# A message-passing kernel: its placement of edges rebuilt, its first node tables built between counting groups

## The edit

- The 125-long rows of keys, which TensorE spread over the partitions in every step, are flipped once by 16 matmuls, written to a DRAM tensor `edge_keys`, and fetched from there to all partitions by one DMA for two steps, in two buffers with a semaphore each. The ranking reads them in 16 bits from SBUF, no longer in 32 bits from PSUM.
- Streams go in pairs through TensorE: four flips and four counts a step with one weight load for both, and four look-ups, no longer eight of each. The flip and the count of step i + 1 are issued in step i.
- VectorE ranks the streams of step i + 1 between the short dependent operations of step i; one of these is gone. The ring of slots has 8 places, not 4, and GpSimd waits for the scatters of four steps ago itself.
- `load_edges(1)` moves from ScalarE's queue, ahead of the counting, to the sync engine's queue, behind the barrier; `load_edges(0)` moves behind the counting.
- The 19 steps of the first node tables are issued between groups of the counting, one after every third group from group 36 on.

The diff, cut to its core (removed lines are in the listing above):

```diff
+KC = 2
+FIRST_LAID, LAID_GAP = 36, 3
+SR = 8
...
+    REC = nc.dram_tensor("edge_records", (SPILL + (P - EP) * SR * NS, RW), F32)
+    KEYS = nc.dram_tensor("edge_keys", (SC, NS * EP), F16)
...
             LOADS = 23
...
+                ])
+                if name == "tensor":
+                    e.wait_ge(order, count[0])
+                    for c in range(2):
+                        for s in range(NS):
+                            last = e.matmul(bank(2 + 2 * c + s // 4)[0:SC // 2, (s % 4) * EP:(s % 4 + 1) * EP],
+                                            key_16[:, s * SC + c * SC // 2:s * SC + (c + 1) * SC // 2], ident_h[:, :], start=True, stop=True)
+                    last.then_inc(s_hpe, 1)
+                if name == "scalar":
+                    e.wait_ge(s_hpe, 1)
+                    for c in range(2):
+                        for h in range(2):
+                            last = e.copy(keys_t[:, c, h * 4 * EP:(h + 1) * 4 * EP], bank(2 + 2 * c + h)[0:SC // 2, 0:4 * EP])
+                    last.then_inc(s_kept, 1)
+                    e.wait_ge(s_kept, 1)
+                    for c in range(2):
+                        e.dma_start(KEYS[c * SC // 2:(c + 1) * SC // 2, :], keys_t[:, c, :]).then_inc(s_kept, 16)
+                serial([
...
                 groups = ET // HG
+                laid = first_table_steps()
+                def lay_tables(g):
+                    if g == FIRST_LAID and name in ("vector", "scalar"):
+                        e.wait_ge(s_init, 16 * LOADS)
+                        e.wait_ge(k_row, 3)
+                        e.wait_ge(k_taken, 16 * NB)
+                    if g >= FIRST_LAID and (g - FIRST_LAID) % LAID_GAP == 0 and (g - FIRST_LAID) // LAID_GAP < len(laid):
+                        serial([laid[(g - FIRST_LAID) // LAID_GAP]])
...
+                    e.wait_ge(s_hpe, groups + 1)
+                else:
+                    for g in range(groups):
+                        lay_tables(g)
+                if name == "scalar":
+                    load_edges(0)
                 if name == "tensor":
                     for g in range(groups):
                         e.wait_ge(s_hdve, g + 3)
...
+                for s in range(1, NS):
+                    steps.append(v(lambda e, s=s: e.tensor_tensor(earlier[:, s, :], earlier[:, s - 1, :], hist[:, s - 1, :], ALU.add)))
+                for s in range(2):
+                    rows = slice(64 * s, 64 * s + NB)
+                    steps.append(v(lambda e, s=s, rows=rows: e.tensor_copy(base[rows, :, s, 0, :], earlier[:, s::2, :])))
...
+                found_ps, bsT = bank(0, 2), bank(2)[:, 0:4 * EP]
+                hist_ps = lambda i: bank(3 + i % 2)[:, 0:8 * NB].rearrange("p (q s b) -> p q s b", q=4, s=2)
+                pair_of = lambda hots, i, q: hots[:, i % 2, 2 * q:2 * q + 2, :].rearrange("p s b -> p (s b)")
                 if name == "sync":
...
+                    e.wait_ge(s_kept, 33)
+                    load_edges(1)
+                    for c in range(ITER // KC):
+                        if c >= 2:
+                            e.wait_ge(s_rank, KC * (c - 1))
+                        e.dma_start(key_rows[:, c % 2, :], KEYS[c * KC:(c + 1) * KC, :].rearrange("i e -> (i e)").partition_broadcast(EP)).then_inc(s_keys[c % 2], 16)
+                        if c % 4 == 3 and (c + 5) // 4 < ITER // JB:
+                            load_edges((c + 5) // 4)
                 if name == "tensor":
...
+                    def flip_and_count(i):
                         e.wait_ge(s_hot, i + 1)
...
+                        if i:
+                            e.wait_ge(s_bst, i)
+                        if i >= 2:
+                            e.wait_ge(s_looked, i - 1)
+                        for q in range(4):
+                            sources = pair_of(one_bs, i, q)
+                            e.matmul(bsT[:, q * EP:(q + 1) * EP], sources, ident_16[:, :], start=True, stop=True)
+                            last = multiply_again(hist_ps(i)[:, q, :, :].rearrange("p s b -> p (s b)"), sources, pair_of(one_bd, i, q), start=True, stop=True)
                         last.then_inc(s_flat, 1)
...
                     def find_bases(i):
                         e.wait_ge(s_bst, i + 1)
...
+                        if i:
+                            e.wait_ge(s_looked, i)
+                        for q in range(4):
+                            o = (q // 2) * 512 + (q % 2) * 4 * NB
+                            last = e.matmul(found_ps[0:EP, o:o + 4 * NB], one_bsT[:, i % 2, q * EP:(q + 1) * EP], base[:, q, :, :, :].rearrange("p s a b -> p (s a b)"),
+                                            start=True, stop=True)
                         last.then_inc(s_found, 1)
+                    flip_and_count(0)
                     for i in range(ITER):
...
+                        find_bases(i)
                         mlp_step(i + LEAD, "flip", READY)
                         mlp_step(i + LEAD - 1, "hide", READY)
...
+                        if i + 1 < ITER:
+                            flip_and_count(i + 1)
                         mlp_step(i + LEAD - 2, "multiply", READY)
...
                 if name == "scalar":
+                    def take_sources(i):
+                        e.wait_ge(s_flat, i + 1)
+                        if i >= 2:
+                            e.wait_ge(s_found, i - 1)
+                        e.copy(one_bsT[:, i % 2, :], bsT).then_inc(s_bst, 1)
+                    take_sources(0)
                     for i in range(ITER):
...
                         mlp_step(i + LEAD, "take", READY)
+                        if i + 1 < ITER:
+                            take_sources(i + 1)
                         mlp_step(i + LEAD - 1, "activate", READY)
                         mlp_step(i + LEAD - 2, "assemble", READY)
...
+                        if i >= 2:
+                            e.wait_ge(s_flat, i - 1)
                         bsv = by_stream(bs_16)[:, :, i:i + 1].broadcast_to([EP, NS, NB])
                         bdv = by_stream(bd_16)[:, :, i:i + 1].broadcast_to([EP, NS, NB])
                         e.scalar_tensor_tensor(home[:, i % 2, :], by_stream(bs_16)[:, :, i], float(NB * P), by_stream(bd_16)[:, :, i], ALU.mult, ALU.add)
...
+                        e.tensor_tensor(one_bs[:, i % 2, :, 0:NB], iota49, bsv, ALU.is_equal)
                         e.tensor_tensor(one_bd[:, i % 2], iota49, bdv, ALU.is_equal).then_inc(s_hot, 1)
+                    def rank_stream(i, s):
+                        if s == 0 and i % KC == 0:
+                            e.wait_ge(s_keys[i // KC % 2], 16 * (i // KC // 2 + 1))
+                        o = (i % KC) * NS * EP + s * EP
+                        last = e.scalar_tensor_tensor(junk[:, s * EP:(s + 1) * EP], key_rows[:, i // KC % 2, o:o + EP], key_f[:, s * SC + i:s * SC + i + 1], lower[:, :],
+                                                      ALU.is_equal, ALU.mult, accum_out=rank[:, i % 2, s:s + 1])
+                        if s == NS - 1:
+                            last.then_inc(s_rank, 1)
                     make_hots(0)
+                    make_hots(1)
+                    for s in range(NS):
+                        rank_stream(0, s)
                     for i in range(ITER):
...
+                        e.wait_ge(s_rank, i + 1)
+                        e.wait_ge(s_flat, i + 1)
                         e.wait_ge(s_found, i + 1)
+                        for s in range(2):
+                            spot = base[64 * s:64 * s + NB, :, s, 0, :]
+                            e.tensor_tensor(spot, spot, hist_ps(i)[64 * s:64 * s + NB, :, s, :], ALU.add)
                         e.wait_ge(s_hot, i + 1)
                         for h in range(2):
...
+                            last = e.tensor_tensor(look[:, 4 * h:4 * h + 4, :, :], found_ps[0:EP, h * 512:h * 512 + 8 * NB].rearrange("p (s a b) -> p s a b", s=4, a=2),
+                                                   one_bd[:, i % 2, 4 * h:4 * h + 4, :].unsqueeze(2).broadcast_to([EP, 4, 2, NB]), ALU.mult)
+                        last.then_inc(s_looked, 1)
+                        more = [0]
+                        def rank_more(n):
+                            for s in range(more[0], more[0] + n):
+                                if i + 1 < ITER:
+                                    rank_stream(i + 1, s)
+                            more[0] += n
+                        rank_more(2)
+                        e.wait_ge(s_looked, i + 1)
+                        e.tensor_reduce(found[:, :, :], look[:, :, :, :], AX.X, ALU.add).then_inc(s_load, 1)
+                        rank_more(2)
+                        e.wait_ge(s_load, 4 * i + 1)
+                        e.tensor_tensor(slot_m[:, :], rank[:, i % 2, :], found[:, :, 0], ALU.add).then_inc(s_load, 1)
+                        rank_more(1)
+                        e.wait_ge(s_load, 4 * i + 2)
```

(100 more changed lines are left out.)

42 lines of the change are left out of this document (7 added, 35 removed).

## The computation

```python
h = relu(layernorm(x))
gate = silu(edge_attr @ F1W + F1b) @ F2W + F2b + (emb[z[src]] * (emb[z[dst]] @ adapt)).sum(-1)
agg = segment_sum(gate * h[dst] * (cutoff(distance) * mult[dst]), src)
h = ln(h + agg / segment_sum(mult[dst], src))
for i in range(4):
    q, k = ln(h @ Wq[i])[src], ln(h @ Wk[i])[dst]
    alpha = segment_softmax((q * k).sum(-1) + 0.1 * (edge_attr * q[:, :40]).sum(-1) + logm[dst], src)
    agg = segment_sum(alpha * (h[dst] @ Wm[i]), src)
    h = ln(h + leaky(concat(h, agg) @ Wu[i]))
x = x + h
h = relu(layernorm(x)); x = x + five steps of a normalised spread over the edges
```

## Where the time went without the edit

| what | value |
|---|---|
| median of 3 runs | 8618.45 us (8612.17 to 8630.44) |
| the profiled execution's own time / its span | 8622.21 us / 8620.4 us |
| PE busy (weight loads beside it) | 7219.1 us, 84% (6378.4 us, 74%) |
| VectorE (DVE) busy | 6065.6 us, 70% |
| ScalarE (ACT) busy | 4666.1 us, 54% |
| GpSimd (POOL) busy | 5511.9 us, 64% |
| scatter DMAs of the placement on POOL, L856 | 1600 of 976 ns mean, 1562.1 us busy, 700.8 us idle before them |
| first and last start of a scatter | 338.0 and 2386.4 us |
| from 0 to 345 us | DMA moves about 362 GB/s |
| from 338 to 2386 us | DMA moves 50 to 55 GB/s |

### One profiled run, no edit

The page is one execution under the profiler, slowest core; times in us unless marked ns, Lnnn a source line. Parts: engine busy times, 40 slices in busy tenths (PEclk is TensorE's granted clock), DMA queues, the critical chain, the costliest instruction groups (busy, mean ns, idle before and its releaser), DMA issues. The chain is left out here.

```text
span 8620.4 us, 308193 instructions
## 1 busy us (share of the span) xinstructions
PE 7219.1 (84%) x150556; PEld 6378.4 (74%) x97734; DVE 6065.6 (70%) x15859; ACT 4666.1 (54%) x14834; POOL 5511.9 (64%) x7877
## 2 busy tenths in 40 slices
PE   7577777766578888885999889997999799987998
PEld 7465555555478888884888778886888688877998
DVE  6566666666678888887888778877888688873111
ACT  0222222222167777773888668885888588870000
POOL 2377777777756666663888678884888588870000
PEclk9776778888789999996999799997999699988999
DMA  9511111111167777772777367763777277745565
GB/s 371 223 56 56 50 56 55 52 56 50 44 206 234 230 230 230 230 230 101 234 235 232 106 214 235 232 204 116 233 234 235 85 239 235 237 157 227 244 245 210
DMA packets 690225, 1540.99 MB, mean 179 GB/s; under 512 B 90636, under 2 KB 394132, under 8 KB 684315
## 3 DMA queue, kind: packets, MB, share of 16 engines
q1 hardware_dynamic: 629373, 1438.50, 49.1%
q0 software_dynamic: 52768, 77.90, 2.9%
q10 hardware_dynamic: 6654, 4.72, 0.2%
HBM read 1101.49 MB, written 419.29 MB: 176 GB/s over the span
## 5 line engine op out<-in xcount | busy, mean ns | idle before, releaser
L1839 ACT ACTIVATE vals<-carry_h,weight 128x49 f32<-128x49 f32 x9604 | 2320.5, 326 | 6.4
L856 POOL DMA_INDIRECT edge_records<-rec_space,slot_all x1600 | 1562.1, 976 | 700.8 <-issue 468.0
L414 PE MATMUL psum<-TT,hd_t 128*128 128x97 bf16 x9604 | 1379.4, 208 | 127.2 <-DMA hs_t<-one_hots 122.2
L408 PE MATMUL psum<-TT,hd_t 128*128 128x97 bf16 x19208 | 1443.4, 208 | 0.0
L414 PEld LDWEIGHTS psum<-TT,hd_t 128*128 128x128 fp8e4 x9604 | 938.3, 98 | 427.1 <-issue 137.7
L1884 POOL TENSOR_TENSOR vals<-vals 128x343 f32<-128x343 f32 x1372 | 1074.0, 783 | 92.9
L1879 POOL TENSOR_TENSOR vals<-vals 128x343 f32<-128x343 f32 x1372 | 1042.1, 760 | 4.7 <-ACT vals L1839 4.7
L1744 DVE SCALAR_TENSOR_TENSOR xks<-recs,psum 128x343 f32<-128x343 f32 x1372 | 695.7, 507 | 349.0 <-PE psum L408 340.4
L798 ACT COPY one_bsT<-psum 49x500 f32<-49x500 f32 x400 | 208.2, 569 | 1325.6 <-PE psum L771 1325.6
L408 PE MATMUL psum<-ts,hs_t 128*128 128x49 bf16 x19208 | 921.4, 184 | 0.0
L1716 PE MATMUL psum<-vals,hs 128*128 128x147 bf16 x9604 | 871.5, 234 | 25.5 <-POOL vals L1884 24.8
(11 more groups left out here) (344 smaller groups left out, 16655.8 us busy)
## 6 DMA issues: line engine op xcount, KB each, us to landing
AJ<-adjacency SPq DMA_DIRECT2D x35, 5488.0 KB, 16.7
recs<-attributes SPq DMA_DIRECT2D x196, 686.0 KB, 5.5
hs<-one_hots SPq DMA_DIRECT2D x392, 336.0 KB, 3.1
one_hots<-hots SPq DMA_DIRECT2D x343, 336.0 KB, 4.2
edge_records<-zeros SPq DMA_DIRECT2D x49, 2278.5 KB, 21.5
recs_g<-edge_records SPq DMA_DIRECT2D x343, 325.5 KB, 5.1
recs<-attributes SPq DMA_DIRECT2D x196, 514.5 KB, 3.7
hd_t<-one_hots SPq DMA_DIRECT2D x196, 448.0 KB, 4.7
```

The source lines that it names most:

```text
L408: return e.add_instruction(mybir.InstMatmult(name=nc.get_next_instruction_name(), engine=mybir.EngineType.PE, ldweights=False, start_tenso ...
L414: e.matmul(out, hot, parts[0], start=True, stop=False)
L856: e.indirect_dma_start(REC[:, :], bass.IndirectOffsetOnAxis(ap=slot_all[:, i % 4, s:s + 1], axis=0), rec_rings[:, (i // 2) % 4, s, i % 2, ...
L1839: last = e.activation(vals[:, c, 0, :], carry_h[:, par(back), c, :], ACT.Copy, scale=weight[:, par(back), c:c + 1])
```

## Expected

The prediction took the clearing of the records, then GpSimd's issue of scatters, as the bounds. Savings counted 0 us; the start's + 4.5 + 1.5 + 2.5 + 4 - 3, about + 9 us, gave 8628 us, between 8610 and 8660 us.

## Timing with the edit

The edit cost 0.54% of the run time.

The changed kernel takes 8664.59 us (median of 8 runs, 8662.06 to 8677.03) against 8618.81 us of the kernel before: a ratio of 1.0054 (95% interval 1.0043 to 1.0065), slower by about 46 us. The profiled executions have spans of 8666.7 and 8620.4 us, 46.3 us apart.

What follows compares the result with a forecast made beforehand.

Steps and rivals of the forecast that it cites:

- GpSimd's issue bounds the placement: Placement: 1600 scatters at 1.275 us make 2040 of 2048 us, so cheaper ranks, flips and look-ups save 0 us.
- building tables between counting groups brings nothing: Before the placement: building node tables between counting groups shortens a stretch already waited out behind the clearing, worth 0 us.
- carried unchanged to the end by GpSimd's fixed rate: Placement: the start's delay of about 9 us reaches the kernel's end unchanged, as scatters keep their rate.
- The wider upper side: Range up to 8660 us: 50 MB of key rows fetched beside the scatters may lengthen them.
- The start: Start of placement: key rows and attributes land after the clearing, then ranks, look-up and slots; about 9 us slower.
- the way to the other side: Clearing ends earlier than counted and lighter placement traffic trims scatters 1%, 20 us, giving about 8607 us; faster by over 0.2%: 0.14.

## Afterwards

### Why the prediction was wrong

Forecast was 8628 us, 9 us slower and most likely within 0.2%; it became 46 us slower, outside the range. The main cause is in the placement's scatters on GpSimd: VectorE's ranks (the 125 x 125 comparisons that number equal keys) now read both their tiles from SBUF, and a scatter that starts during one is held. 390 of 1600 scatters take over 0.98 us where 79 did, their sum grows from 1562.1 to 1590.4 us, and the idle time between them stays the same (487 us). Of the 28.3 us more, 24.4 lie on scatters that start at a rank. Moving one of the two operands (the mask) to PSUM in the changed kernel took away all of these and brought 15.6 us back on the whole; 8.6 us came up at the one-hots, the comparisons of 125 x 392 that mark each edge's block and read two SBUF tiles in both kernels. Giving the kernel before two SBUF operands in its ranks (ScalarE copied the keys there), with no other part of the change, cost 65.7 us of scatter time, 23.2 at the ranks and 41.5 at the one-hots. The second cause is the first fetch of the key rows, 16.8 us. Asked for earlier and on a queue with nothing ahead of it, it gave 15.0 us back. With both edits the kernel stood at a ratio of 1.0004 (0.9994 to 1.0014), where the two causes alone would have left 1.0016.

- That GpSimd's issue bounds the placement, so that cheaper ranks and flips bring nothing: right. TensorE was busy 1077 us and no longer 1467 us from 338 to 2386 us, and the gap between scatters stayed at 0.305 us.
- That building tables between counting groups brings nothing: right in the trace. The last step of the preparation ended at 302.8 us, later than the 285.1 us of the kernel before, and the barrier ahead of the placement opened at 316.5 us, after the sync engine had issued the last clearing DMA (304.6 to 310.0 us).
- That the late start is "carried unchanged to the end by GpSimd's fixed rate": this step failed. The rate was taken as fixed from the median, 969 ns, though the mean of the kernel before, 976 ns, and its longest, 1349 ns, already showed held scatters, 11.7 us in all; 76 of its 79 scatters over 0.98 us overlapped the one-hots, which read two SBUF tiles. That the change makes the ranks operations of this kind, from PSUM and SBUF to SBUF and SBUF, was in the diff. The wider upper side was given to the traffic of the key rows. That traffic costs nothing: as many rows of the same size fetched beside the old placement left the mean at 974 ns.
- The start: the mechanism was right, its sum of 9 us was mis-sized, and it was 16.8 us. The rows came 15.8 us after the clearing had landed, where 6 us were counted, because the DMA moved 82 GB/s on average from 331 to 346 us, and not the 398 GB/s of the clearing that was taken for the loads; why it was that slow, no run shows. From the first rank to the first scatter it took 8.5 us, not 6.5, of which 4 were an estimate that no row carried. The clearing ended 6.6 us earlier, not 3.
- That lighter traffic on the engines trims each scatter by 1%, the way to the other side: nothing of the kind; the shortest scatter takes 965 ns in every run.

The Trainium skill, "SBUF — State Buffer", section "Who interferes with whom", says that a VectorE instruction with two SBUF inputs contends with a GpSimd instruction that reads SBUF, and that one with at most one such input, outside the modes that use both ports, does not. The runs agree for a scatter, whose list of slots lies in SBUF: in the kernel before, the scatters that start at a rank average 968 ns with keys from PSUM and 1034 ns with both operands in SBUF. The page also says, in its summary of rules for kernel authors, that the second to issue is blocked until the first is done. The traces agree in this too: a scatter that starts just after a one-hot (0.56 us) takes up to 1.38 us, one that starts 0.40 us after it 0.97 us, and one that starts before it 0.97 us though the whole one-hot runs beside it. The most that a rank (0.34 us) adds is 0.13 us.

Open: with the mask in PSUM the scatters still take 12.7 us more than in the kernel before. 12.2 of them lie on scatters that start at a one-hot, 156 with a mean of 1129 ns against 189 with 1037 ns, so fewer start there, but nearer to the one-hot's beginning. No edit moved the one-hots alone, so that their new place in the step causes this is read from the traces and not shown.

### What to carry to other kernels

Where GpSimd sets the pace, count for each VectorE operation beside it how many of its operands lie in SBUF: taking one from SBUF in place of PSUM made VectorE no faster here (ranks of 343 against 345 ns in the median) and the scatters slower. Then ask where in such an operation GpSimd's instructions start, since only one that starts during it was held. An engine with a fixed rate is judged by its mean and its longest, not by its median; ask of the long ones what ran beside them. And a load that the first step needs does not belong behind a queue full of other work, however small it is: 0.5 MB asked for at 318 us arrived at 346 us.

### What the runs showed that had not been expected

- Ranks with both tiles in SBUF cost their own scatters about the same in both kernels, 23.2 us in eight in a row and 24.4 us broken up by a 0.97 us reduction and short operations. What differs is the one-hots behind them, 41.5 us more against 3.6: a scatter held 0.07 us at a rank makes the next one start later, which can then begin early in a one-hot and not near its end, and take 1.28 us for 0.99.
- 16-bit rows in SBUF gave the ranks no speed: a median of 343 ns against 345 ns for 32 bits from PSUM.
- 50 MB more of DMA traffic, from 52 to 77 GB/s, left scatters of 125 records each untouched, with landing at a median of 2.4 us against 2.3 us.
